# Scales and columns loaded from ScalarE's queue, and the fourth column normalised behind the last query

## What was changed

In the steady sequences (all but the last, which has no successor) ScalarE's queue issues the loads of the column tiles, the store of the scales and their spread, in place of SyncE's: the columns 0 and 1 behind pair 4, the store in pair 5, the spread in pair 6, the columns 2 and 3 behind pair 6. VectorE normalises column 0 behind the join of pair 7 (before: behind pair 6), columns 1 and 2 behind pair 7, and column 3 behind the subtraction of the last query; GpSimd's sums, which wait for all four columns, follow. The feed-forward output is scaled into `kvb[:, 1]` instead of `kvb[:, 0]`. ScalarE copies the first three of GpSimd's sums behind all four queries instead of one behind each of the first three.

```diff
 # SyncE, sequence
-                    if j == 5 and not last:
-                        store_scales(b)
...
-                    if j == 6 and not last:
-                        spread_scales(b)
...
-                    if j == 4 and not last:
-                        sp.wait_ge(roots_due, b + 3)
-                        load_col(b, 0)
-                        load_col(b, 1)
-                    if j == 5 and not last:
-                        load_col(b, 2)
-                        load_col(b, 3)
 # ScalarE
+            def load_col(b, k):
+                act.dma_start(xz[:, k, :], x_cols[b + 1, k]).then_inc(x_in, 16)
+
+            def store_scales(b):
+                act.wait_ge(stats_set, b + 1)
+                act.dma_start(row_scales[b + 1], nxt[:, 0:2, :]).then_inc(scales_out, 16)
+
+            def spread_scales(b):
+                act.wait_ge(scales_out, b * 16 + 16)
+                act.dma_start(kvb[:, 0].rearrange("p a d -> p (a d)"),
+                              row_scales[b + 1].rearrange("p a r -> (p a r)").partition_broadcast(P)
+                              ).then_inc(row_scales_in, 16)
 # ScalarE, sequence
                     snapshot(b, j, 3)
+                    if j == 5 and not last:
+                        store_scales(b)
+                    if j == 6 and not last:
+                        spread_scales(b)
                     even_high(b, j)
...
                     if j == 4 and not last:
                         roots(b + 3, slice(0, R))
+                        load_col(b, 0)
+                        load_col(b, 1)
+                    if j == 6 and not last:
+                        load_col(b, 2)
+                        load_col(b, 3)
                 for q in range(K):
                     scaled_q(b, q)
-                    if not last and q < 3:
+                if not last:
+                    for q in range(3):
                         rows_hi(b, q)
-                if not last:
                     for k in range(K):
                         split_hi(b + 1, k, False)
                     rows_hi(b, 3)
 # VectorE, outputs_7
-                ffn_scaled(b, 0)
-                ffn_scaled(b, 1)
+                two = kvb[:, 1, 0, :], kvb[:, 1, 1, :]
+                ffn_scaled(b, 0, two)
+                ffn_scaled(b, 1, two)
...
                 query_lo(b, 3)
                 if not last:
+                    dve.wait_ge(res_set, b * R + R)
+                    normalise_cols(base, b, 3, False)
+                    dve.wait_ge(z_set, b * K + 2 * K)
                     for i in range(3):
                         rows_lo(b, i)
 # VectorE, behind_join
                 if j == 7 and not last:
-                    normalise_cols(base, b, 1, False)
+                    normalise_cols(base, b, 0, False)
 # VectorE, behind_split
-                if j == 6 and not last:
-                    normalise_cols(base, b, 0, False)
                 if j == 7 and not last:
+                    normalise_cols(base, b, 1, False)
                     normalise_cols(base, b, 2, False)
-                    normalise_cols(base, b, 3, False)
 # VectorE, sequence
-                if not last:
-                    dve.wait_ge(z_set, b * K + 2 * K)
                 outputs_7(base, b, last)
```

More of the change, by code:

```diff
@@ L1296, in residual, with ffn_scaled @@
                 step(nc.vector.tensor_tensor(res[:, r, :], res[:, r, :], bout_bc[:], ALU.add))
-            def ffn_scaled(b, r):
+            def ffn_scaled(b, r, scaled=(kb, vb)):
                 dve.wait_ge(down_mm, b * H + H)
@@ L1302, in ffn_scaled, with ffn_added @@
                     dve.wait_ge(res_set, b * R + (r - 1))
-                nc.vector.scalar_tensor_tensor(out=(kb, vb)[r % 2], in0=banks[r][:], scalar=cur[:, 2, r:r + 1],
+                nc.vector.scalar_tensor_tensor(out=scaled[r % 2], in0=banks[r][:], scalar=cur[:, 2, r:r + 1],
                                                in1=dscale_bc[:], op0=ALU.mult, op1=ALU.mult).then_inc(ffn_read, 1)
-            def ffn_added(b, r):
+            def ffn_added(b, r, scaled=(kb, vb)):
                 dve.wait_ge(ffn_read, b * R + (r + 1))
-                nc.vector.scalar_tensor_tensor(out=res[:, r, :], in0=(kb, vb)[r % 2], scalar=cur[:, 0, r:r + 1],
+                nc.vector.scalar_tensor_tensor(out=res[:, r, :], in0=scaled[r % 2], scalar=cur[:, 0, r:r + 1],
                                                in1=res[:, r, :], op0=ALU.add, op1=ALU.add).then_inc(res_set, 1)
@@ L1462, in outputs_7 @@
                 landed(base, count[0])
-                ffn_scaled(b, 0)
-                ffn_scaled(b, 1)
-                ffn_added(b, 0)
-                ffn_added(b, 1)
+                two = kvb[:, 1, 0, :], kvb[:, 1, 1, :]
+                ffn_scaled(b, 0, two)
+                ffn_scaled(b, 1, two)
+                ffn_added(b, 0, two)
+                ffn_added(b, 1, two)
                 query_lo(b, 0)
                 query_lo(b, 1)
-                ffn_scaled(b, 2)
-                ffn_scaled(b, 3)
+                ffn_scaled(b, 2, two)
+                ffn_scaled(b, 3, two)
                 query_lo(b, 2)
-                ffn_added(b, 2)
-                ffn_added(b, 3)
+                ffn_added(b, 2, two)
+                ffn_added(b, 3, two)
                 query_lo(b, 3)
                 if not last:
+                    dve.wait_ge(res_set, b * R + R)
+                    normalise_cols(base, b, 3, False)
+                    dve.wait_ge(z_set, b * K + 2 * K)
                     for i in range(3):
```

## The program it belongs to

```python
xn = layernorm(x)                                  # per row
Xn = layernorm(xn) * gamma + beta
Q, K, V = split(Xn @ W_in + b_in, 3)               # 512 columns each
K, V = rotary(K, 256), rotary(V, 256)
A = 0.5 * sum(K / norm(K) * V / norm(V), over rows) + 0.5     # one number per feature
attn = (A * Q) @ W_out + b_out + xn
hidden = relu((xn @ sign(up).T) * up_scale)        # 2048 wide
ffn = (hidden @ sign(down).T) * down_scale * output_scale
out = x + attn + ffn
```

## Where the time went without the edit

| | before |
| --- | --- |
| time, median of 3 runs | 820.8 us (820.49 to 821.66) |
| the profiled execution's own time, and its span | 820.75 us, 819.0 us |
| TensorE busy | 808.8 us, 99% of the span |
| VectorE busy | 632.4 us, 77% |
| ScalarE busy | 346.6 us, 42% |
| GpSimd busy | 180.8 us, 22% |
| a column tile's transfer, issue to landing | 4.0 us median |

### Its profile

One profiled execution on the slowest core, in us unless ns is written; L12 is line 12 of the kernel. 1 busy time (PEld: TensorE's weight loads), 2 busy tenths in 40 slices (PEclk: granted clock), 3 DMA queues, 4 the chain that ended last, 5 costly groups with the idle time before them and its releaser, 6 DMA issues.

```text
span 819.0 us, 13300 instructions
## 1 busy us (share of the span) xinstructions
PE 808.8 (99%) x4206; PEld 690.0 (84%) x4206; DVE 632.4 (77%) x1211; ACT 346.6 (42%) x699; POOL 180.8 (22%) x194
## 2 busy tenths in 40 slices
PE   8999999999999999999999999999999999999998
PEld 6788888887888988899888988889888898888986
DVE  7965776889768887787977879778896788968644
ACT  5675333453335343354424445144451543425432
POOL 3379003665022020220203102120021300222000
PEclk9999999999999999999999999999999999999999
DMA  8397627594128752288323882347813577135621
GB/s 286 104 316 244 225 76 271 180 315 166 52 84 251 243 169 82 91 254 251 117 102 91 261 274 66 102 127 251 273 41 116 165 239 249 46 108 174 189 82 52
DMA packets 81447, 139.01 MB, mean 170 GB/s; under 512 B 10240, under 2 KB 19584, under 8 KB 81408
## 3 DMA queue, kind: packets, MB, share of 16 engines
q1 hardware_dynamic: 81408, 138.56, 52.3%
HBM read 116.47 MB, written 22.05 MB: 169 GB/s over the span
## 4 chain that ended last, share of the span: by engine, by line
PE 86%; DVE 5%; DMA 5%; issue 1%; POOL 1%; SPq 1%; ACT 0%; DVEq 0%; POOLq 0%; ACTq 0%
PE bank L1745 10%; PE bank L1744 10%; PE bank L1732 9%; PE bank L1733 9%; PE bank L1592 9%; PE bank L1591 9%; PE bank L1590 9%; PE bank L1647 5%; PE bank L1648 5%; PE bank L1649 5%; DMA kvb<-row_scales 3%; PE bank L1790 2%; PE bank L1791 2%; PE bank L1778 2%; PE bank L1779 2%
## 5 line engine op out<-in xcount | busy, mean ns | idle before, releaser
L1745 PE MATMUL bank<-down_ring,hid_lo 128*128 128x512 f32 x384 | 151.3, 394 | 0.0
L1744 PE MATMUL bank<-down_ring,hid_hi 128*128 128x512 f32 x384 | 150.4, 392 | 0.0
L885 ACT ACTIVATE snap<-bank,uscale_c 128x256 f32<-128x256 f32 x144 | 68.5, 475 | 95.0 <-PE bank L1733 94.5
L1732 PE MATMUL bank<-sz_hi,up_ring 128*128 128x256 f32 x384 | 99.4, 285 | 2.6 <-DVE full L1167 2.5
L843 ACT ACTIVATE junk<-kvb 128x512 bf16<-128x512 f32 x64 | 40.2, 628 | 141.5 <-DVE kvb L1130 111.7
L1733 PE MATMUL bank<-sz_lo,up_ring 128*128 128x256 f32 x384 | 98.3, 283 | 0.0
L1167 DVE SCALAR_TENSOR_TENSOR full<-bank,uscale_c,snap 128x256 f32<-128x256 f32 x144 | 68.8, 481 | 34.2 <-ACT snap L885 17.7
L1745 PEld LDWEIGHTS bank<-down_ring,hid_lo 128*128 128x128 f32 x384 | 72.6, 189 | 11.4
L1744 PEld LDWEIGHTS bank<-down_ring,hid_hi 128*128 128x128 f32 x384 | 72.5, 189 | 10.6
L1732 PEld LDWEIGHTS bank<-sz_hi,up_ring 128*128 128x128 f32 x384 | 72.9, 190 | 10.0 <-DVE full L1167 5.9
L1198 DVE SCALAR_TENSOR_TENSOR hid_lo<-full,hid_hi 128x512 fp32r<-128x512 f32 x96 | 66.1, 720 | 17.1 <-ACT hid_hi L908 17.1
(11 more groups left out here) (224 smaller groups left out, 1993.0 us busy)
## 6 DMA issues: line engine op xcount, KB each, us to landing
up_ring<-up_store SPq DMA_DIRECT2D x150, 256.0 KB, 3.0
down_ring<-down_store SPq DMA_DIRECT2D x96, 256.0 KB, 2.9
res<-in_x SPq DMA_DIRECT2D x8, 1024.0 KB, 5.3
out<-res SPq DMA_DIRECT2D x32, 256.0 KB, 2.0
xz<-in_x_cols SPq DMA_DIRECT2D x28, 256.0 KB, 4.0
xz<-in_x SPq DMA_DIRECT2D x24, 256.0 KB, 3.9
up_ring<-up_store SPq DMA_DIRECT2D x48, 128.0 KB, 3.2
xz<-in_up SPq DMA_DIRECT2D x16, 256.0 KB, 3.4
```

The source lines that it names most:

```text
L885: nc.scalar.activation(snap[:, i - 1, :], X, ACT.Copy, scale=uscale_c[:, c:c + 1]).then_inc(snapped, 1)
L1732: mm(region, sign, hi, start=(p in (1, 5, 2) and k == 0), stop=False, skip_group_check=True)
L1744: mm(banks[r][:], hid_hi[:, c % HID_SLOTS, s], sign, start=(c == 0), stop=False)
L1745: last = mm(banks[r][:], hid_lo[:, c % HID_SLOTS, s], sign, start=False, stop=(c == H - 1))
```

## Timing with the edit

Run time went up by 2.6%.

| | before | after |
| --- | --- | --- |
| time, median of 4 runs | 821.03 us (820.49 to 821.66) | 843.14 us (840.55 to 843.37) |
| ratio after/before | | 1.0262 (95%: 1.0240 to 1.0283) |
| span of the profiled execution | 819.0 us | 841.2 us |
| TensorE busy, share of the span | 808.8 us, 99% | 817.7 us, 97% |
| mean granted TensorE clock | 1.000 | 0.991 |

What follows compares the result with a forecast made beforehand. TensorE, busy 99% of the span, was taken as the bound. About -3 us for the removed wait and 6.5 us for the seam stops gave net +3.5 to +4 us: 824.5 us, range 820.0 to 828.0.

Steps and rivals of the forecast that it cites:

- The wait before the last up-product goes, about 3 us: Steady sequences: moving column 0's normalisation behind the join removes TensorE's four waits, 2.5 us together, about -3 us with restarts.
- A serial chain at the seam leaves TensorE 1.3 us short, 6.5 us in five sequences: Between sequences: 11.7 us of chain plus handovers and restart against 10.7 us available; stop 1.3 us, in five sequences 6.5 us.
- The transfers fit in ScalarE's gaps, and should not move the end: ScalarE's queue: the transfers it issues fit in gaps of about 0.9 us between snapshots and should not move the end much.
- GpSimd no longer runs beside VectorE's output work: VectorE's output work: GpSimd no longer runs beside it, which should not move the end much.
- The rival for the other side: At the seam: GpSimd's sums, away from busy VectorE, close it within the projection; only the removed wait counts, 818 us; faster 0.12.

## Afterwards

### Why the direction was right and the size was not

The forecast was 824.5 us, 3.7 us slower than before; measured were 843.1 us, 22.1 us slower. The changed kernel loses its time mainly at the seam between two sequences, because column 3 and GpSimd's four sums were moved behind the last query: in five sequences TensorE stands 2.6 to 2.7 us before the next sequence's first product (13.2 us by the profile), and its clock then falls to 1.2 GHz behind four of the five stops (about 7 us). Column tiles that land late add stops of 3.1 us. They are no small thing by themselves: with column 3 and the sums put back ahead of the queries and the tiles still late, the kernel took 841.4 us, as VectorE then fell behind in the projection; with both put back it took 825.5 us. The runs give the ladder (the kernel before took 821.0 to 821.9 us beside them):

| columns 2 and 3 loaded | column 0 normalised | column 3 and sums | time, us | ratio to before (95%) |
| --- | --- | --- | --- | --- |
| early | behind pair 6 | ahead of the queries | 819.8 | 0.9956 to 0.9998 |
| early | behind pair 7 | ahead of the queries | 825.5 | 1.0034 to 1.0065 |
| early | behind pair 7 | behind the last query | 837.3 | 1.0155 to 1.0222 |
| late (as changed) | behind pair 7 | ahead of the queries | 841.4 | 1.0204 to 1.0273 |
| late (as changed) | behind pair 7 | behind the last query (as changed) | 843.1 | 1.0240 to 1.0283 |

Read downwards in the first three rows and the last one, column 0 costs 5.7 us, column 3 with the sums 11.8, the late loads 5.9. Read over the second, fourth and last row, the late loads cost 15.9 us and column 3 with the sums 1.8. The two don't add freely: either one alone brings on most of the loss, and while the tiles land late, putting column 3 back only moves the stop into the projection (14.6 us of waits). Column 0's price is that of one normalisation more behind pair 7: before, the third query's subtraction ended at 310.86 and the projection took that query up at 311.49, so 2.35 us more did not fit. Where column 3 is ahead of the queries, the feed-forward output also goes through the old half of the buffer again; ScalarE copies the first three sums behind all four queries in every row.

Step by step:

- "The wait before the last up-product goes, about 3 us": right. The 2.5 us of that wait are not in the profile after; with the transfers moved to ScalarE's queue and VectorE's columns left where they were before, 2.0 us of it stayed.
- "A serial chain at the seam leaves TensorE 1.3 us short, 6.5 us in five sequences": the mechanism was right, but this step failed by its size: the stop was 2.77 us in the first sequence, and about 14 us in five with restarts. The forecast had 11.7 us of work from the query's end to the last split column; from ScalarE's start on that query (311.34) to the chain's end (324.73) it was 13.4 us. Two parts were missed. GpSimd's third sum took 1.74 us, not 1.30, as the same instruction does in the trace of before, where I read the second sum's row instead. And VectorE has to subtract three of the sums before the columns: two of these subtractions took 1.55 us beside GpSimd, where one took 0.68 without it before, so the last four started only at 322.25, behind VectorE's own work, and ended 1.9 us after ScalarE's last copy (322.82). The Trainium skill, "SBUF — State Buffer", section "Who interferes with whom", says that a VectorE instruction with two SBUF inputs contends with a GpSimd instruction that reads SBUF; these rows, 1.55 against 0.68 us, agree.
- What the sum did not have at all, beyond a restart: the clock. Behind four of the stops matmuls took 0.63 us instead of 0.39, which cost about 1.7 us each time, 6.8 us together. That TensorE's standing still causes this is shown: with 11 extra matmuls in each stop the clock stayed full and the kernel took 835.7 us, 7.5 us less, with more work done. The Trainium skill, "TensorE: Matmul & The Clock Gate", section "HAM oscillation — how this bites in real kernels", tells of a matmul kernel that waits for a transfer after each block and starts every next block at the slow clock. The trace agrees in four of five stops, of 2.61 to 2.70 us of idle time; behind the other one, of 2.61 us, the clock held.
- "The transfers fit in ScalarE's gaps, and should not move the end": the issues did fit, and by themselves cost nothing (819.8 us with the transfers alone, columns 2 and 3 issued a pair earlier than in the change). But that they should not move the end failed: the landing was missed. Columns 2 and 3 are issued about 3 us ahead of the normalisation, which waits for all four: VectorE stood 2.2 to 3.4 us in each sequence (13.3 us in all), the join and the hidden splits slipped, and TensorE stood 3.1 us. With the two loads a pair earlier the kernel took 837.3 us.
- "GpSimd no longer runs beside VectorE's output work": right, and that work got faster (1.40 and 1.28 us instead of 3.03 and 2.38). But the interference did not go; it moved to the subtractions in the chain at the seam, where TensorE waits for it.
- The rival for the other side, that GpSimd's sums would run fast enough to close the seam, did not come: GpSimd took 5.95 us for the four, as before (315.84 to 321.79; 301.83 to 307.79 before).

The sum by the traces: +14.0 (13.2 and five restarts of 0.16) for the seam, +6.8 for the clock, +3.9 for the hidden splits (3.1 and restarts), -3.1 for the old wait (2.5 and four restarts): 21.6 of the 22.2 us between the spans. About 1 us of that difference lies ahead of the first transfer that moved (a snapshot of pair 4 starts at 275.20 after and at 274.24 before), so the terms are right to about a microsecond and no better.

Which part of the 5.9 us of the late loads beyond the 3.9 us of visible stops belongs to the loads, and which to that microsecond at the start, stays open. Why the clock held behind the fourth stop stays open too. It is no property of that sequence: with the two loads a pair earlier it held behind the first of the five stops and fell behind the fourth.

### What to carry to other kernels

When work moves off one wait, follow its new place to the next consumer on the busiest engine: here 2.35 us of normalisation in each sequence, moved to be rid of 2.5 us of waits in all, went into a stretch in which VectorE had 0.6 us to spare. Price a serial chain from the rows of the very instructions in it, with all that stands ahead of each in its engine's order and with their length beside the engine that will then run; and where the chain makes TensorE stand for microseconds, add what the clock takes behind the stop. When an experiment undoes one of two late things and nothing changes, look where the stop went before dropping the theory, and undo both: here one alone saved 1.8 or 5.9 us, and both together 17.7.

### What the runs showed of the hardware

- TensorE's granted clock fell from 2.4 to 1.2 GHz behind four of five stops of 2.6 us, and matmuls behind them took 0.63 instead of 0.39 us until it rose again; filled with matmuls the same stretch kept the full clock. Behind stops of about 2.1 us it fell in three of ten cases: one of five with column 3 put back ahead of the queries, two of five with the columns split ahead of the sums. Behind the stops of 0.7 to 1.3 us in the changed kernel it stayed.
- VectorE's 128x512 subtraction of two SBUF tiles took 0.68 us alone and 1.55 us beside GpSimd's tensor operations; four in a row took 5.78 us instead of 2.48 when they ran beside them.
- In the changed kernel ScalarE's queue issued a 256 KB transfer in 0.34 to 0.39 us without delaying its next activation: the snapshot behind two such issues began at 290.70, 0.95 us after the one before it had ended, the same gap as in the kernel before.
